# Perceiver cross attention: two key steps made one stage on TensorE, with value products two steps behind

## The edit

Steps 2k and 2k + 1 become one stage. In a stage PE makes scores and turning of the first step, scores and turning of the second, then up to two extras, then the value products of both chunks that were turned two steps before. `pt` holds four turned chunks instead of two. The extras and the exponentials get new places: the key projection of step 4 of window 0 goes to the first stage, the first value projection of window 1 from step 1 to the second stage, and exponentials stand behind the second turning of a stage. ACT takes its uses in the new order, and moves the finished accumulator at step 0 of the third window behind instead of step 7 of the second. The load of the next weights waits also for the mixed use of window 0.

```diff
--- before.py
+++ after.py
@@ -47,27 +47,22 @@
     return (-2, s + 2) if s < 6 else (-1, s - 6)
 
 
-def multiplied_at(h, s):
-
-    if s == 0:
-        return -2, 1
-    return turned_at(h, s - 1)
-
-
-EXTRA = {(0, 0): ("V", 0, 3), (0, 1): ("K", 0, 2), (0, 2): ("X", 0, 0), (0, 4): ("K", 0, 3),
-         (1, 1): ("V", 1, 0), (1, 2): ("X", 1, 0), (1, 3): ("V", 1, 1), (1, 4): ("K", 1, 0), (1, 5): ("V", 1, 2),
-         (1, 7): ("K", 1, 1)}
-
-
-def extra_at(h, s):
-
-
-    return EXTRA.get((h, s))
-
-
-
-
-EXPS = ((0, 3, 1, 0, 2, 1, 1, 0), (0, 2, 0, 2, 2, 2, 0, 0))
+
+
+
+EXTRA = {(0, 0): (("V", 0, 3), ("K", 0, 2)), (0, 1): (("X", 0, 0), ("K", 0, 3)),
+         (1, 1): (("X", 1, 0), ("V", 1, 0)), (1, 2): (("V", 1, 1), ("K", 1, 0)), (1, 3): (("V", 1, 2), ("K", 1, 1))}
+
+
+def extras_at(h, stage):
+
+
+    return EXTRA.get((h, stage), ())
+
+
+
+
+EXPS = ((3, 3, 1, 1), (0, 3, 3, 2))
 
 
 def use_there(g, use):
@@ -87,10 +82,10 @@
 def pair_uses():
     uses = []
     for h in range(2):
-        for s in range(STEPS):
-            uses += [("S", h, s), ("T", h, s)]
-            if extra_at(h, s):
-                uses.append(extra_at(h, s))
+        for stage in range(STEPS // 2):
+            for s in (2 * stage, 2 * stage + 1):
+                uses += [("S", h, s), ("T", h, s)]
+            uses += extras_at(h, stage)
     return uses
 
 
@@ -156,7 +151,7 @@
     q_sb = sb("q_x", [P, TT, P])
     scores = sb("scores", [P, 2, 2, S])
     probs = sb("probs", [P, 2, S])
-    pt = sb("pt", [P, 2, 2 * CH])
+    pt = sb("pt", [P, 4, 2 * CH])
     cand = sb("cand", [P, 2, 2, 8 * NG])
     cand_left = sb("cand_left", [P, 2, 8 * NG])
     top = sb("top", [P, 2, 2, TOPK])
@@ -266,6 +261,7 @@
             if g + 1 < PAIRS:
 
                 sp.wait_ge(ring_full, at(g, ("K", 0, KVN - 1)) + 1)
+                sp.wait_ge(ring_free, at(g, ("X", 0, 0)) + 1)
                 load_weights((g + 1) % NB)
                 if g % NB == NB - 1:
                     for n in range(KVN - 1):
@@ -519,36 +515,39 @@
 
         def one_window(g, h):
             w = window(g, h)
-            for s in range(STEPS):
-                use = ("S", h, s)
-                if there(g, use):
-                    act.wait_ge(ring_full, at(g, use) + 1)
-                    copy(scores[:, h, :, s * CH:(s + 1) * CH],
-                         ring[slot_of(g, use)][:].rearrange("p (a n) -> p a n", a=2)).then_inc(ring_free, 1)
-                if s == 7 and unit_there(g, h, 2):
-                    act.wait_ge(pv_done, 8 * (w - 2) + 8)
-                    copy(oT[:], o_acc[h][:, 0:P]).then_inc(o_taken, 1)
-                use = ("T", h, s)
-                if there(g, use):
-                    _, c = turned_at(h, s)
-                    act.wait_ge(ring_full, at(g, use) + 1)
-                    copy(pt[:, c % 2, :].rearrange("p (n a q) -> p a n q", a=2, q=D),
-                         ring[slot_of(g, use)][:].rearrange("p (a n q) -> p a n q", a=2, q=D)).then_inc(ring_free, 1)
+            for stage in range(STEPS // 2):
+                for s in (2 * stage, 2 * stage + 1):
+                    use = ("S", h, s)
+                    if there(g, use):
+                        act.wait_ge(ring_full, at(g, use) + 1)
+                        copy(scores[:, h, :, s * CH:(s + 1) * CH],
+                             ring[slot_of(g, use)][:].rearrange("p (a n) -> p a n", a=2)).then_inc(ring_free, 1)
+                    if s == 0 and unit_there(g, h, 3):
+                        act.wait_ge(pv_done, 8 * (w - 3) + 8)
+                        copy(oT[:], o_acc[1 - h][:, 0:P]).then_inc(o_taken, 1)
+                    use = ("T", h, s)
+                    if there(g, use):
+                        _, c = turned_at(h, s)
+                        act.wait_ge(ring_full, at(g, use) + 1)
+                        copy(pt[:, c % 4, :].rearrange("p (n a q) -> p a n q", a=2, q=D),
+                             ring[slot_of(g, use)][:].rearrange("p (a n q) -> p a n q", a=2, q=D)).then_inc(ring_free, 1)
                 if unit_there(g, h, 1):
-                    for e in range(sum(EXPS[h][:s]), sum(EXPS[h][:s + 1])):
+                    for e in range(sum(EXPS[h][:stage]), sum(EXPS[h][:stage + 1])):
                         exponentials(w - 1, 1 - h, e)
-                use = extra_at(h, s)
-                if use and there(g, use):
+                for use in extras_at(h, stage):
+                    if not there(g, use):
+                        continue
                     kind, _, n = use
                     if kind == "X":
                         mixed(g, h)
-                    elif kind == "K":
-                        act.wait_ge(ring_full, at(g, use) + 1)
-                        copy(keys[:, n * WIDE_CH:(n + 1) * WIDE_CH], ring[slot_of(g, use)][:]).then_inc(ring_free, 1)
                     else:
                         act.wait_ge(ring_full, at(g, use) + 1)
-                        copy(values[:, n * 8:(n + 1) * 8, :].rearrange("p a d -> p (a d)"),
-                             ring[slot_of(g, use)][:]).then_inc(ring_free, 1)
+                        src = ring[slot_of(g, use)][:]
+                        if kind == "K":
+                            copy(keys[:, n * WIDE_CH:(n + 1) * WIDE_CH], src).then_inc(ring_free, 1)
+                        else:
+                            copy(values[:, n * 8:(n + 1) * 8, :].rearrange("p a d -> p (a d)"), src)\
+                                .then_inc(ring_free, 1)
 
         for g in range(2):
             for h in range(2):
@@ -648,15 +647,15 @@
                 for head in range(2):
                     cols = slice(head * D, (head + 1) * D)
                     ins = pe.matmul(o_acc[par][cols, 0:P], values[:, c * (CH // P) + k, cols],
-                                    pt[:, c % 2, head * CH + k * P:head * CH + (k + 1) * P],
+                                    pt[:, c % 4, head * CH + k * P:head * CH + (k + 1) * P],
                                     start=(c == 0 and k == 0), stop=(c == STEPS - 1 and k == CH // P - 1))
             return ins
 
         def turned_use(g, h, s):
 
-            if s:
-                return at(g, ("T", h, s - 1))
-            return at(g, ("T", 0, 7)) if h else at(g - 1, ("T", 1, 7))
+            if s >= 2:
+                return at(g, ("T", h, s - 2))
+            return at(g, ("T", 0, s + 6)) if h else at(g - 1, ("T", 1, s + 6))
 
         def mixed(g, h, slot):
             w = window(g, h)
@@ -680,22 +679,24 @@
 
         def one_window(g, h, with_mask):
             w = window(g, h)
-            for s in range(STEPS):
-                use = ("S", h, s)
-                if there(g, use):
-                    begin(g, use)
-                    if isinstance(g, int) and g == 0 and h == 0 and s in (4, 6):
-                        pe.wait_ge(ring_free, at(g, ("K", 0, s // 2)) + 1)
-                    score(g, h, s, slot_of(g, use), with_mask).then_inc(ring_full, 1)
-                use = ("T", h, s)
-                if there(g, use):
-                    back, c = turned_at(h, s)
-                    begin(g, use)
-                    pe.wait_ge(masked, 8 * (w + back) + 2 * (c // 2) + 2)
-                    pe.sem_inc(turn_begun, 1)
-                    turn(c, slot_of(g, use)).then_inc(ring_full, 1)
-                use = extra_at(h, s)
-                if use and there(g, use):
+            for stage in range(STEPS // 2):
+                for s in (2 * stage, 2 * stage + 1):
+                    use = ("S", h, s)
+                    if there(g, use):
+                        begin(g, use)
+                        if isinstance(g, int) and g == 0 and h == 0 and s in (4, 6):
+                            pe.wait_ge(ring_free, at(g, ("K", 0, s // 2)) + 1)
+                        score(g, h, s, slot_of(g, use), with_mask).then_inc(ring_full, 1)
+                    use = ("T", h, s)
+                    if there(g, use):
+                        back, c = turned_at(h, s)
+                        begin(g, use)
+                        pe.wait_ge(masked, 8 * (w + back) + 2 * (c // 2) + 2)
+                        pe.sem_inc(turn_begun, 1)
+                        turn(c, slot_of(g, use)).then_inc(ring_full, 1)
+                for use in extras_at(h, stage):
+                    if not there(g, use):
+                        continue
                     kind, _, n = use
                     slot = slot_of(g, use)
                     begin(g, use)
@@ -710,10 +711,10 @@
                         if n == 0:
                             pe.wait_ge(weights_v_in, 16 * g + 16)
                         project_v(n, slot).then_inc(ring_full, 1)
-                back, c = multiplied_at(h, s)
-                if unit_there(g, h, -back):
-                    pe.wait_ge(ring_free, turned_use(g, h, s) + 1)
-                    multiply((h + back) % 2, c).then_inc(pv_done, 1)
+                if unit_there(g, h, 2):
+                    for c in (2 * stage, 2 * stage + 1):
```

(2 more changed lines are left out.)

## What the kernel has to compute

```python
def xattn(x, ctx, Wq, Wk, Wv, Wo, inv_temp):        # x (4, 256, 256), ctx (4, 4096, 256), f32
    q = (x @ Wq).reshape(b, t, H, D).transpose(0, 2, 1, 3) * inv_temp   # H = 16, D = 64
    k = (ctx @ Wk).reshape(b, s, H, D).transpose(0, 2, 1, 3)
    v = (ctx @ Wv).reshape(b, s, H, D).transpose(0, 2, 1, 3)
    scores = einsum('bhtd,bhsd->bhts', q, k) / sqrt(D)
    full = softmax(scores)
    threshold = top_k(scores, 32)[..., -1:]
    sparse = full * (scores >= threshold)
    sparse = sparse / (sum(sparse, -1) + 1e-08)
    return einsum('bhts,bhsd->bhtd', sparse, v).transpose(0, 2, 1, 3).reshape(b, t, H * D) @ Wo
x = x + xattn(layernorm(x), ctx, ...)
```

## Baseline

| | us |
|---|---|
| median of 3 executions | 2912.64 |
| the profiled execution, its own time | 2905.08 |
| its span | 2903.3 |
| PE busy | 2689.2 (93%) |
| PEld (weight loads) busy | 1863.8 (64%) |
| DVE busy | 2131.5 (73%) |
| ACT busy | 2054.2 (71%) |
| value products L650, mean of one | 0.279 |
| value projections L596, mean of one | 0.279 |
| key projections L588, mean of one | 0.608 |

### Profiler output for the unedited kernel

The page is one execution under the profiler, slowest core; times in us unless marked ns, Lnnn a source line. Parts: engine busy times, 40 slices in busy tenths (PEclk is TensorE's granted clock), DMA queues, the critical chain, the costliest instruction groups (busy, mean ns, idle before and its releaser), DMA issues. The chain is left out here.

```text
span 2903.3 us, 69161 instructions
## 1 busy us (share of the span) xinstructions
PE 2689.2 (93%) x25812; PEld 1863.8 (64%) x25812; DVE 2131.5 (73%) x7817; ACT 2054.2 (71%) x3132; POOL 118.4 (4%) x268
## 2 busy tenths in 40 slices
PE   6999999999999999999999999999999995566685
PEld 3666666666666666666666666666666674344553
DVE  4877777777777777777777777777777775856555
ACT  4888888888888888888888888888888783122321
POOL 0000000000000000000000000000000000000000
PEclk9999999999999999999999999999999997678877
DMA  2000000010000000200000001000000001000000
GB/s 84 7 9 8 8 8 8 22 51 8 8 8 8 8 8 8 66 8 8 8 8 8 8 7 63 8 8 8 8 8 6 8 6 62 1 4 1 4 4 4
DMA packets 43882, 42.39 MB, mean 15 GB/s; under 512 B 24032, under 2 KB 38528, under 8 KB 43648
## 3 DMA queue, kind: packets, MB, share of 16 engines
q1 hardware_dynamic: 43648, 40.18, 4.7%
HBM read 39.12 MB, written 1.05 MB: 14 GB/s over the span
## 5 line engine op out<-in xcount | busy, mean ns | idle before, releaser
L362 DVE MAX8 cand<-scores 128x8 f32<-128x128 f32 x4096 | 830.9, 278 | 500.0 <-issue 492.4
L474 ACT ACTIVATE scores<-ring 128x1024 f32<-128x1024 f32 x512 | 526.1, 1028 | 284.3 <-PE ring L627 281.7
L406 DVE SCALAR_TENSOR_TENSOR probs<-scores,top,probs 128x1024 f32<-128x1024 f32 x512 | 641.5, 1272 | 3.3 <-POOLq L309 3.3
L498 ACT ACTIVATE probs<-scores,neg_max 128x1024 f32<-128x1024 f32 x512 | 584.1, 1148 | 0.8 <-DVE neg_max L382 0.8
L627 PE MATMUL ring<-keys,q_x 64*128 64x512 f32 x2048 | 578.8, 643 | 5.7 <-issue 5.6
L650 PE MATMUL o_acc<-pt,values 128*64 128x128 f32 x8192 | 560.8, 279 | 1.8 <-ACT pt L474 1.7
L474 ACT ACTIVATE pt<-ring 128x1024 f32<-128x1024 f32 x512 | 526.0, 1028 | 6.8 <-PE ring L642 6.8
L650 PEld LDWEIGHTS o_acc<-pt,values 128*64 128x64 f32 x8192 | 437.2, 136 | 145.4 <-issue 103.5
L642 PEld LDWEIGHTS ring<-ident,probs 64*128 64x128 f32 x8192 | 337.9, 139 | 274.6 <-issue 274.6
L596 PE MATMUL ring<-wv_x,ctx_sb 128*128 128x128 f32 x4096 | 492.5, 279 | 0.0
L588 PE MATMUL ring<-ctx_sb,wk_x 128*128 128x512 f32 x1024 | 476.0, 608 | 0.1
(11 more groups left out here) (182 smaller groups left out, 1637.5 us busy)
## 6 DMA issues: line engine op xcount, KB each, us to landing
ctx_sb<-ctx_t SPq DMA_DIRECT2D x16, 1024.0 KB, 5.1
wq_x<-w_pack SPq DMA_DIRECT2D x32, 128.0 KB, 2.3
wk_x<-w_pack SPq DMA_DIRECT2D x32, 128.0 KB, 2.2
wv_x<-w_pack SPq DMA_DIRECT2D x32, 128.0 KB, 2.2
wo_x<-w_out SPq DMA_DIRECT2D x32, 128.0 KB, 2.0
x_sb<-x SPq DMA_DIRECT2D x1, 1024.0 KB, 6.0
out<-x_out SPq DMA_DIRECT2D x8, 128.0 KB, 1.7
gate_in<-w_gate SPq DMA_DIRECT2D x1, 768.0 KB, 6.4
```

Source lines behind the costliest of these rows:

```text
L362: last = dve.max(cand[:, h, head, 8 * k:8 * k + 8], scores[:, h, head, k * GRP:(k + 1) * GRP])
L406: dve.scalar_tensor_tensor(out=probs[:, head, chunk], in0=scores[:, par, head, chunk], scalar=top[:, par, head, TOPK - 1:TOPK], in1=probs[ ...
L474: return act.activation(dst, src, ACT.Copy)
L498: act.activation(probs[:, head, chunk], scores[:, par, head, chunk], ACT.Exp, bias=neg_max[:, par, head:head + 1], scale=float(D) ** -0.5, ...
```

## Forecast, written ahead of the run

The prediction took PE, never resting in the cross attention, as the bound: a new wait on DVE less the saving, about 2.3 us in each of some 30 pairs, adds 69 us, giving 2980 us, range 2925 to 3020.

## On the chip

New time over old: 1.0554, so slower.

The changed kernel takes 3072.03 us (3069.59 to 3085.06) against 2914.43 us of the kernel before in the same comparison: the ratio is 1.0554 (95% interval 1.0527 to 1.0582). It is slower by about 158 us, outside the predicted range on the slow side. The profiled execution has a span of 3067.7 us.

The account below looks back on a forecast made before the run.

Parts of the forecast that it names:

- PE sets the pace, and work on PE hid the mask chain: Cross attention: PE is busy 899.77 of 900 us, so any new wait counts; DVE's mask ended just ahead of the third turning.
- The wait was forecast at 3.3 to 4.3 us a pair: Third turning of an odd window: DVE needs 19.8 to 20.8 us from step 4's score, PE 16.5 us, so PE waits.
- The wait was priced as a wait only: Third turning of an odd window: PE's 3.3 to 4.3 us wait counted by length alone, with no term for a slower clock.
- The place of the key projection: Even window: moving it from between steps 4 and 5 to ahead of step 4 takes PE work off the path to the turning.
- The saving, 0 to 2 us a pair, 1.2 as the likeliest: PE's hand-overs: eight of 16 in a pair become product after product, joined projections remove a few more; 0 to 2 us saved.
- The new hand-over from turning to score: PE's order within a joined stage: it may eat part of the 0 to 2 us saving; no size of its own given.
- The sum: Steady pairs: wait less saving, about 2.3 us for each of some 30 pairs, 69 us, giving 2980 us.
- The strongest other side: Cross attention: DVE gets scores soon enough, PE doesn't wait, 2 us a pair saved, 2853 us; faster given 0.09.

## Looking back

### Why the prediction was wrong

The direction and the place were right, the size was not: 2980 us were forecast, with a range to 3020 us, and 3072 us were measured, 158 us above the kernel before. Two terms of the forecast's sum failed: the wait of each pair was put at 3.3 to 4.3 us and was 5.5 us, and the slower clock behind the wait, 1.9 us a pair, was put at nothing.

**The main cause.** The change moved a value projection of 3.7 us, which PE used to make ahead of the third turning of each odd window, behind that turning. The turning needs a mask that DVE makes only after the group tops of the last scores, the top 32 of the unit, and more masks. Without the projection PE arrives early and waits: 4.5 us in the pair that was read, 5.5 us with two shorter waits on the same chain. Put back there, with PE's work unchanged, the kernel took 2950.4 us, 122 of the 158 us less. The rest is in waits of that kernel, 1.9 us a pair for a ring buffer and 1.8 us on masks, less the 2.0 us that the joined steps save. Moving the extra projections alone, in the kernel before, without any stage, made it 3160.2 us.

**PE sets the pace, and work on PE hid the mask chain.** Right. PE was busy for 899.77 of 900 us before, for 837.45 of 900 us after, and over the whole execution of 160.1 us idle ahead of the turnings 150.8 us ended with a DVE mask.

**The wait was forecast at 3.3 to 4.3 us a pair.** Mis-sized: 5.5 us. PE got to the turning in 15.6 us (three bare stages of 4.88 us and 0.96 us for a score), 0.9 us sooner than the 16.5 us of the forecast, because the stage's own saving came off it; that part was counted as a saving elsewhere. And DVE needed 21.2 us from the start of the step 4 scores, not 19.8 to 20.8 us, because it did not start with these scores. Its first mask waited for an overflow flag that ACT hands over only behind three exponentials, and began 1.8 us behind the start of these scores; the group tops stood behind it. With ACT taking the mixed use, which carries the flag, ahead of the exponentials, DVE's group tops began 2.3 instead of 3.3 us behind the score, from score to turning it was 20.2 us, in the forecast range, and the kernel took 3049.4 us. The forecast had followed one of two predecessors of DVE's chain. Its DVE time held once the other was out of the way.

**The wait was priced as a wait only.** This step failed by omission. After it PE ran with a granted clock of 0.51, the 1.2 GHz level, for 6.2 us in the pair that was read; the next score took 1.81 instead of 0.92 us to its turning. Six matmuls of 384 columns, whose result nobody reads, put into the wait, which left the wait as long, kept the granted clock at 1.00 and made the kernel faster: 3025.2 us, 47 us less, 1.9 us of a mean pair. The Trainium skill, in "TensorE: Matmul & The Clock Gate", Part 1, puts it as activity that releases a throttle, so that an idle PE falls to half rate; both traces agree, with 0.51 behind the idle wait and 1.00 behind the filled one.

**The place of the key projection.** The forecast had counted its move ahead of step 4 as a cause, since it took work out of the path from step 4 to the turning. This was right in part only. Put back between steps 5 and 6, it took 1.6 us off the 5.5 us of waits on masks, not its own 3.6 us, because it made the scores of step 6 the late ones. A wait of 1.85 us on the ring and a second stretch at a low clock (0.75) came with it, and the kernel took 3148.6 us. By the durations of the chain, an estimate, DVE needs 11.8 us from the last scores of the window to the turning and PE has 9.3 us, so only work behind these scores can cover it; the place that the projection had before, between steps 4 and 5, was not tried with joined steps.

**The saving, 0 to 2 us a pair, 1.2 as the likeliest.** In the range, at its top. A stage took 4.88 us against 5.15 us of two steps, and with the waits taken off a pair had 72.0 us of PE work against 74.03 us, both in the kernel with the value projection put back (75.71 less 3.7 us) and in the one with the filled wait (77.55 less 5.5 us). About half of a stage's 0.27 us comes from the two value products in a row, as forecast (1.90 us against twice 1.02 us). The new hand-over from turning to score, which the forecast feared would eat part of it, added to it: 0.50 us, where a value product had followed the turning after 0.59 us.

**The sum.** Per pair 5.5 us of waits and 1.9 us of clock, less 2.0 us saved, give 5.4 us, and 79.47 less 74.03 us were measured; in 29 to 31 pairs that is 157 to 167 us, against 158 us. The forecast had 3.5 less 1.2, 2.3 us. The 3.5 us lie in the lower part of its own 3.3 to 4.3 us: with the middle, 3.8 us, it would have come to 2991 us, and with its longest wait and no saving to 3042 us, so that its range to 3020 us was narrower than its terms.

**The strongest other side** was that joined stages would bring 2853 us once PE doesn't wait. The saving is there, but the wait-free kernel was not reached: with the value projection back and ACT taking the mixed use first it took 2930.4 us, 1.0085 of the kernel before (1.0056 to 1.0114). Exponentials in blocks of three hold ACT for 3.4 us, and the ring of three buffers stops PE for about 2.0 us a pair; in six of 29 pairs the clock fell behind that wait and they took 1.4 us more. That this is what is left is read from the trace; that an even spread would mend it was not tried.

### What to carry to other kernels

Before independent work is moved along the engine that sets the pace, ask which chain of another engine it hides, and measure the chain from every one of its predecessors, not only from the likeliest: here the chain could have gone on from the copied scores about 1.1 us before the flag and the mask behind it let it. A wait that newly appears on TensorE in the middle of steady work can have two prices, its length and the slower clock behind it. Grouping the uses of a short ring of buffers saves a few tenths of a microsecond a stage on one engine (0.27 us here), but a block of other work on the engine that empties the ring may then cost more than that: three exponentials stopped PE for about 2.0 us a pair.

### What the runs showed of the hardware

More work in a wait can be a gain: six matmuls of 384 columns, about 4.1 us, made the kernel 47 us faster by keeping the granted clock at 1.00. In the changed kernel the clock was 1.00 behind waits of 0.42 and 0.61 us, and 0.51 behind the wait of 4.5 us. Waits of nearly 2 us fell on either side: with the value projection put back, a wait of 1.66 us left it at 1.00; with the mixed use taken first as well, one of 1.91 us left it at 1.00 in 23 of 29 pairs and was followed by a mean of 0.71 in six; with the key projection put back, one of 1.85 us was followed by a mean of 0.75. The price of the same wait of 4.5 us differed from pair to pair too: steady pairs of the changed kernel took 78.86 to 80.33 us, while all steady pairs of the kernel with the filled wait but the first took 77.54 to 77.56 us.

Two value products in a row took 1.90 us where one had taken 1.02 us up to the next score, and a turning was followed by a score after 0.50 us, by a value product after 0.59 to 0.61 us: the order of the forms of matmuls on TensorE changed the time of the same work by 5% of a stage (4.88 against 5.15 us).
